# Four transformer blocks on eight cores: reciprocals and joins through PSUM, another order of loads and splits, fewer dummy products, a norm one product later

## What was changed

Six things change.

- Reciprocals in blocks 1 to 3: the reciprocal of the turned denominators is written in place in PSUM, and copied, broadcast, from PSUM to `rec_x`; before, it went to a small tile in SBUF and from there by a maximum of the tile with itself. The odd group of heads is scaled into PSUM and added from there to the even one; before, it was scaled in SBUF and added from there.
- Block 3's loads: w_1 and w_2 before w_o. GpSimd scales the distances of heads 6 and 8 before it splits the first piece of w_1, and stays one scaling further ahead.
- Dummies: `WARM_SHIFT` for block 2 goes from 5 to 2, `WARM_LAST` from 16 to 5.
- Block 2's second product for v moves into the attention's step 3, as in block 1.
- The MLPs of blocks 0 to 2: the second chunk's norm is turned, modulated and rounded after hidden tile 7 and not 6. In the second chunk's MLP, hidden tile 0 is split between two steps of the next norm's statistics.
- Block 0: k's second chunk is split before the first chunk's values are stored.

```diff
-WARM_SHIFT = 5
+WARM_SHIFT = {1: 5, 2: 2}
-WARM_LAST = 16
+WARM_LAST = 5
...
                 loads = [lambda: load_proj(l, 0), lambda: load_proj(l, 1), lambda: load_w1(l), lambda: load_w2(l)]
+                if l == LAST:
+                    loads = loads[2:] + loads[:2]
...
                     scale_dist(2)
                     scale_dist(4)
+                    scale_dist(6)
                     for m in range(F // D):
+                        scale_dist(8 + 2 * m)
                         split_w1(m)
-                        scale_dist(6 + 2 * m)
-                    scale_dist(14)
...
-                        keep_warm(TS[2 - l], WARM_SHIFT)
-                    if s == V1_AT and l == 1:
+                        keep_warm(TS[2 - l], WARM_SHIFT[l])
+                    if s == V1_AT:
                         project_v(l, 1)
...
                 for f in range(FT + LAGM):
                     if f < FT:
                         hidden(l, c, f)
+                    if c == 0 and l < LAST and f == FT - 1:
+                        turn_normed(l, 1, 1)
                     if f >= LAGM:
                         mlp_out(l, c, f - LAGM)
-                    if c == 0 and l < LAST and f == 6:
-                        turn_normed(l, 1, 1)
...
                     project_q(l, 1)
-                if l != 1:
+                else:
                     project_v(l, 1)
...
                     gelu(l, c, f)
-                    if c == 0 and l < LAST and f == 6:
+                    if c == 0 and l < LAST and f == FT - 1:
                         round_normed(l, 1, 1)
...
                 last.then_inc(S["stats_ready"], 1)
+                if between:
+                    between()
                 dve.wait_ge(S["stats_ready"], n)
...
-                V.reciprocal(rec[:, gg % 2, :, :], den).then_inc(S["rec_ready"], 1)
+                den = ps[:, W[1], 0:NC].rearrange("p (i j e) -> p i j e", i=CT, j=GH)[:, :, :, col:col + 1]
+                V.reciprocal(den, den).then_inc(S["rec_ready"], 1)
                 dve.wait_ge(S["rec_ready"], n)
-                TT(rec_x[:, gg % 2, :, :].rearrange("p i (j e) -> p i j e", j=GH)[:, :, :, own], wide, wide, ALU.max).then_inc(S["rec_spread"], 1)
+                V.tensor_copy(own_columns(gg), den.broadcast_to([P, CT, GH, HD])).then_inc(S["rec_spread"], 1)
...
-                if l < LAST:
+                if l < LAST and g % 2 == 0:
                     TT(o, o, r, ALU.mult).then_inc(S["out_normed"], 1)
+                elif l < LAST:
+
+                    TT(r, o, r, ALU.mult).then_inc(S["out_scaled"], 1)
+                    dve.wait_ge(S["out_scaled"], (group(l, gg)) // 2)
+                    TT(va[:, c, g - 1, :], va[:, c, g - 1, :], r, ALU.add).then_inc(S["out_normed"], 1)
...
-                    norm_stats(l + 1, 0, 0)
+                    norm_stats(l + 1, 0, 0, lambda: split_hidden(l, 1, 0))
                 for f in range(FT):
-                    split_hidden(l, c, f)
+                    if c == 0 and l < LAST and f == FT - 1:
+                        norm_mod(l, 1, 1, lambda: split_hidden(l, 0, FT - 1))
+                    elif c == 0 or f:
+                        split_hidden(l, c, f)
...
-                    if c == 0 and l < LAST and f == 6:
-                        norm_mod(l, 1, 1)
...
             split_q(0, 0)
+            split_k(0, 1)
             store_values(0, 0)
-            split_k(0, 1)
             split_q(0, 1)
```

More of the change, by code:

```diff
@@ L289, in blocks_kernel @@
                  "peak_ready max_cleared max_done max_joined shift_turned shift_kept shift_set scores_ready exp_done values_done out_taken "
-                 "dtr_ready rec_cleared rec_ready rec_spread spread_ready out_normed out_joined guard_ready "
+                 "dtr_ready rec_cleared rec_ready rec_spread spread_ready out_scaled out_normed guard_ready "
                  "proj_done x_added1 x_added2 x1_ready x2_ready hid_summed hid_rounded hid_split mlp_used "
@@ L411, in den_col @@
             return 0 if gg % 2 else HD
-        def pair(l, c, p):
-            return PAIRS * (2 * (l - 1) + c) + p + 1
         def k_head(l, i):
@@ L1019, in proj @@
                 else:
-                    pe.wait_ge(S["out_joined"], pair(l, c, PAIRS - 1))
+                    pe.wait_ge(S["out_normed"], group(l, c * G + G - 1))
                 if l == 0 and c:
@@ L1035, in proj_part @@
                         pe.wait_ge(S["ld_wo"], 16 + 128 * l)
-                pe.wait_ge(S["out_joined"], pair(l, 0, p))
+                pe.wait_ge(S["out_normed"], group(l, 2 * p + 1))
                 for i in range(CT):
@@ L1560, in set_gate, with norm_stats @@
                 TT(gates[:, r, :], gates[:, r, :], ps[:, bank, 0:D], ALU.add).then_inc(S["gates_set"], 1)
-            def norm_stats(l, which, c):
+            def norm_stats(l, which, c, between=None):
                 n = norm(l, which, c)
@@ L1737, in slot_free, with own_columns, spread_rec, reciprocals @@
                     dve.wait_ge(S["max_cleared"], 1)
-            def spread_rec(l, gg, den):
-                n = group(l, gg)
+            def own_columns(gg):
+                own = slice(HD, Q4) if gg % 2 else slice(0, HD)
+                return rec_x[:, gg % 2, :, :].rearrange("p i (j e) -> p i j e", j=GH)[:, :, :, own]
+            def spread_rec(g, den):
+                V.reciprocal(rec[:, g % 2, :, :], den).then_inc(S["rec_ready"], 1)
+                dve.wait_ge(S["rec_ready"], group(LAST, g))
+                wide = rec[:, g % 2, :, :].unsqueeze(3).broadcast_to([P, CT, GH, HD])
+                TT(own_columns(g), wide, wide, ALU.max).then_inc(S["rec_spread"], 1)
+            def reciprocals(l, gg):
+                n, col = group(l, gg), den_col(gg)
+                dve.wait_ge(S["dtr_ready"], n)
                 if n == 1:
                     dve.wait_ge(S["rec_cleared"], 1)
-                V.reciprocal(rec[:, gg % 2, :, :], den).then_inc(S["rec_ready"], 1)
+                den = ps[:, W[1], 0:NC].rearrange("p (i j e) -> p i j e", i=CT, j=GH)[:, :, :, col:col + 1]
+                V.reciprocal(den, den).then_inc(S["rec_ready"], 1)
                 dve.wait_ge(S["rec_ready"], n)
-                own = slice(HD, Q4) if gg % 2 else slice(0, HD)
-                wide = rec[:, gg % 2, :, :].unsqueeze(3).broadcast_to([P, CT, GH, HD])
-                TT(rec_x[:, gg % 2, :, :].rearrange("p i (j e) -> p i j e", j=GH)[:, :, :, own], wide, wide, ALU.max).then_inc(S["rec_spread"], 1)
-            def reciprocals(l, gg):
-                dve.wait_ge(S["dtr_ready"], group(l, gg))
-                spread_rec(l, gg, ps[:, W[1], 0:NC].rearrange("p (i j e) -> p i j e", i=CT, j=GH)[:, :, :, den_col(gg)])
+                V.tensor_copy(own_columns(gg), den.broadcast_to([P, CT, GH, HD])).then_inc(S["rec_spread"], 1)
             def normalise(l, gg):
@@ L1758, in normalise @@
                 r = ps[:, spread_bank(l, gg), 0:NC]
-                if l < LAST:
+                if l < LAST and g % 2 == 0:
                     TT(o, o, r, ALU.mult).then_inc(S["out_normed"], 1)
+                elif l < LAST:
+                    TT(r, o, r, ALU.mult).then_inc(S["out_scaled"], 1)
+                    dve.wait_ge(S["out_scaled"], (group(l, gg)) // 2)
+                    TT(va[:, c, g - 1, :], va[:, c, g - 1, :], r, ALU.add).then_inc(S["out_normed"], 1)
                 else:
-                    low = low32[:, gg % 2, :]
+                    low, at = low32[:, gg % 2, :], 5 * (g // 2) + 2 * (g % 2)
                     TT(o, o, r, ALU.mult).then_inc(S["guard_ready"], 1)
-                    dve.wait_ge(S["guard_ready"], 2 * gg + 1)
+                    dve.wait_ge(S["guard_ready"], at + 1)
                     TSC(low, o, 0.0, None, ALU.min).then_inc(S["guard_ready"], 1)
[L1767 to L1772, removed]
+                    dve.wait_ge(S["guard_ready"], at + 2)
+                    STT(out=o, in0=o, scalar=0.0, in1=low, op0=ALU.max, op1=ALU.add).then_inc(S["guard_ready" if g % 2 else "out_normed"], 1)
+                    if g % 2:
+                        dve.wait_ge(S["guard_ready"], at + 3)
+                        TT(va[:, c, g - 1, :], va[:, c, g - 1, :], o, ALU.add).then_inc(S["out_normed"], 1)
             def attention(l):
@@ L1838, in attention3 @@
                             dve.wait_ge(S["p3_ready"], GU * (g + 1))
-                            spread_rec(LAST, g, den3[:, :, GH * g:GH * (g + 1)])
+                            spread_rec(g, den3[:, :, GH * g:GH * (g + 1)])
                     u = s - LAG3T
```

## The computation

```
# blocks 1 and 2
x = x + gate1 * (softmax(q k' / 4) v) @ w_o
x = x + gate2 * (gelu(norm2(x) @ w_1 + b_1) @ w_2 + b_2)
# block 3
scores = q k' / 4 - torus_dist * torus_scale[head]
x = x + (softmax(scores) v) @ Wout
x = x + gelu(norm2(x) @ W1 + b1) @ W2 + b2
```

## Where the time went without the edit

| | before |
|---|---|
| time, median of 2 runs (lowest, highest) | 386.28 us (383.57, 388.99) |
| the profiled execution's own time | 384.85 us |
| its span on the slowest core | 383.1 us |
| TensorE busy | 350.5 us (91%) |
| VectorE busy | 259.1 us (68%) |
| ScalarE busy | 213.8 us (56%) |
| GpSimd busy | 157.0 us (41%) |
| dummy products (L738), records and busy | 206, 29.6 us |
| rec_x written by VectorE (L1748) | 20 times, median 392 ns |
| spans of the eight cores | 376.9 to 383.1 us |

### Profiler output for the unedited kernel

One profiled execution on the slowest core, in us unless ns is written; L12 is line 12 of the kernel. 1 busy time (PEld: TensorE's weight loads), 2 busy tenths in 40 slices (PEclk: granted clock), 3 DMA queues, 4 the chain that ended last, 5 costly groups with the idle time before them and its releaser, 6 DMA issues. The chain is left out here.

```text
span 383.1 us, 7434 instructions; the slowest of 8 cores (376.9 to 383.1 us)
## 1 busy us (share of the span) xinstructions
PE 350.5 (91%) x2746; PEld 282.9 (74%) x2746; DVE 259.1 (68%) x624; ACT 213.8 (56%) x449; POOL 157.0 (41%) x243
## 2 busy tenths in 40 slices
PE   7989899899999999999988999999999977798986
PEld 7578678898876765688987777755889964454776
DVE  3652675858998875377488898855575855699642
ACT  4643443622675758745543775767654347689162
POOL 2599464100029408462100159039070332998020
PEclk9999999999999999999998999999999999899999
DMA  7999359924133300000164044000000546000000
GB/s 162 308 275 331 121 116 216 208 76 118 48 120 115 102 35 0 2 2 1 43 180 124 15 142 163 1 4 2 5 2 0 155 120 223 0 2 0 3 2 27
DMA packets 15032, 34.20 MB, mean 89 GB/s; under 512 B 2234, under 2 KB 11259, under 8 KB 12940
## 3 DMA queue, kind: packets, MB, share of 16 engines
q1 hardware_dynamic: 14484, 33.26, 30.8%
q10 hardware_dynamic: 512, 0.46, 0.4%
HBM read 25.91 MB, written 0.28 MB: 68 GB/s over the span
## 5 line engine op out<-in xcount | busy, mean ns | idle before, releaser
L1347 ACT ACTIVATE probsT<-ps 128x512 f32<-128x512 f32 x128 | 73.6, 600 | 38.6 <-PE ps L975 35.2
L975 PE MATMUL ps<-q_ring,k_ring 128*128 128x256 f32 x256 | 55.2, 299 | 2.1 <-ACT probsT L1347 1.8
L588 POOL TENSOR_TENSOR rstd<-veps,neg_half 128x2 f32<-128x2 f32 x15 | 10.5, 703 | 111.7 <-DVE veps L1584 99.5
L975 PEld LDWEIGHTS ps<-q_ring,k_ring 128*128 128x128 f32 x256 | 42.0, 190 | 13.3 <-ACT probsT L1347 7.3
L1721 DVE TENSOR_REDUCE neg_max<-ps 128x1 f32<-128x512 f32 x64 | 41.2, 684 | 9.4 <-PE ps L922 9.4
L618 POOL TENSOR_TENSOR w_lo<-w,w_hi 128x256 fp32r<-128x256 f32 x64 | 47.2, 770 | 0.0
L1407 ACT ACTIVATE hid_hi<-ps,vec 128x256 fp32r<-128x256 f32 x56 | 26.7, 476 | 31.7 <-PE ps L1158 31.4
L1711 DVE TENSOR_REDUCE neg_part<-ps 128x2 f32<-128x512 f32 x64 | 40.1, 684 | 6.2 <-PE ps L913 6.2
L1851 DVE TENSOR_TENSOR hid_lo<-ps,hid_hi 128x256 fp32r<-128x256 f32 x56 | 23.2, 421 | 22.9 <-ACT ps L1408 22.9
L988 PE MATMUL ps<-probsT,v_aug 128*32 128x256 f32 x512 | 34.3, 385 | 0.0
L612 POOL CAST w_hi<-w 128x256 fp32r<-128x256 f32 x64 | 24.5, 429 | 22.6 <-DMA w<-in_w 22.6
(11 more groups left out here) (171 smaller groups left out, 832.2 us busy)
## 6 DMA issues: line engine op xcount, KB each, us to landing
w<-in_w SPq DMA_DIRECT2D x8, 1024.0 KB, 7.6
q_ring<-stage SPq DMA_DIRECT2D x29, 128.0 KB, 2.4
ada_rest<-in_ada_w SPq DMA_DIRECT2D x1, 3584.0 KB, 30.1
k_ring<-stage SPq DMA_DIRECT2D x22, 128.0 KB, 2.4
q_ring<-zeros_ones SPq DMA_DIRECT2D x5, 512.0 KB, 9.6
k_ring<-zeros_ones SPq DMA_DIRECT2D x5, 512.0 KB, 19.9
w_qkv<-in_wqkv SPq DMA_DIRECT2D x3, 768.0 KB, 5.5
rows<-in_rows SPq DMA_DIRECT2D x1, 1152.0 KB, 15.9
```

The source lines that it names most:

```text
L975: last = mm(ps[:, TS[u % 2], NC * j:NC * (j + 1)], k_ring[:, k_head(l, i), P * kt:P * (kt + 1)], q_ring[:, c, i, :], start=True, stop=True)
L1347: A(probsT[:, prob_tile(u), :], ps[:, TS[u % 2], :], ACT.Exp).then_inc(S["exp_done"], 1)
```

## Measured

Run time went down by 3.2%.

| | before | after |
|---|---|---|
| time, median (lowest, highest) | 385.8 us (383.57, 391.62), 10 runs | 373.45 us (372.08, 374.7), 11 runs |
| ratio to before | | 0.9677 (95% interval 0.9639 to 0.9716) |
| the profiled execution's own time | 384.85 us | 372.08 us |
| its span on the slowest core | 383.1 us | 370.3 us |
| spans of the eight cores | 376.9 to 383.1 us | 369.5 to 370.3 us |

The kernel became 3.2% faster, 12.35 us by the medians. The cores came together too. The view of the cores after: span and mean granted TensorE clock, and under them the medians of the two dies.

What follows compares the result with a forecast made beforehand. TensorE, busy 91%, was taken as the bound, leaving its idle time, dummy products and outside holdups; 4.0 + 2.3 + 1.6 + 1.4 + 0.8 + 0.2 = 10.3 us off 384.85 gives 374.6, stated as 376.0 us, range 372.0 to 381.0.

Steps and rivals of the forecast that it cites:

- The main cause: Block 3's attention: w_1 loaded first and head 6 scaled before any split remove 2.8 us idle and 1.2 us slow products, 4.0 us.
- The dummies ahead of block 3: In front of block 3's attention, 11 of 21 dummies go, 2.6 us, of which 2.3 counted, as the keys' loads land close behind.
- Block 0: TensorE's 1.8 us wait for the split of k's second chunk, behind a store awaiting a load; split first, -1.6 us.
- Block 2: v's second product leaves the path to the first shift and fills a 1.47 us wait; with three dummies fewer, -1.4 us together.
- The MLPs: Later norm in the MLPs and the split set between the statistics take bubbles of 0.3 to 0.5 us each, -0.8 in all.
- Reciprocals and joins through PSUM: In attentions where VectorE doesn't set the pace, they shorten VectorE steps: -0.2 us.
- The strongest way to slower: Fewer dummies drop TensorE's clock ahead of block 3's attention: 14.4 us more, about 389 us; slower by over 2%: 0.03.
- the discount from 374.6 to 376.0: Whole kernel: some of the 10.3 us gain will meet the next wait, so 376.0 us is said instead of 374.6.

## Review

### Why the prediction was right, and where it wasn't

The prediction said 376.0 us, in a range of 372.0 to 381.0, and named the terms that carried it; the kernel took 373.45. Its sum, 10.3 us before a discount, was 2 us short of the 12.35 measured. By the stretches of the middle core its terms gave 8.6 us, less than it said, and the time gained more because the slowest core did. That sum and time lie so near is in part luck.

**The main cause** is that in block 3's attention VectorE waited for the scaled distances of head 6, which stood on GpSimd behind a split of w_1, whose load came late: 2.0 to 3.0 us on seven cores and 4.68 on the slowest. With both the load's place and GpSimd's order put back the kernel took 381.85 us, 8.4 more than the changed kernel, and VectorE waited 3.3 to 6.4 us. The prediction named this mechanism and gave it 4.0 us, and that is the term that it mis-sized. It priced the idle time and the slow products of one core. On that core the stage from the first maximum on took 51.9 us and takes 46.4 now, 5.5 less; on the middle core it went from 48.55 to 45.6, 2.95 less. It also took the two new orders as one remedy. They are two, and each nearly does alone: with the loads put back alone the kernel took 374.12 us, with GpSimd's order put back alone 374.06, and the stage lost 1.2 and 1.05 us.

**The dummies ahead of block 3**, eleven fewer, were given 2.3 us, and the stretch gave 2.1. Put back alone they cost 2.1 us there, and 1.8 us of the whole span on the four cores whose clock stayed at full in block 0. What the sum missed is that this term depends on the first. With block 3's old orders and few dummies, the way from block 2's end to the attention's residual took 62.95 us, against 61.8 in the kernel before with all dummies: an earlier start only lengthened the wait for a load that came no sooner. Adding the two as if each stood alone came out near the truth only because both were in the change.

**Block 0.** The split of k's second chunk ahead of the store was given 1.6 us. TensorE's wait for this split was 0.4 us on four cores before and 1.3 to 3.2 on the others, by when the load of rows landed; now it is 0.4 on all. The middle core won 0.5 us by the end of block 0's attention. The core with the 3.2 us wait got there at 52.7 us, against 45.9 to 47.3 for all cores now: it had the lower clock from 27 to 33 us besides, which no core of the changed kernel shows there. So the term gave little on most cores and more than 1.6 on the late ones. With this part put back alone the kernel took 375.1 us, 1.7 more, but with an interval that overlaps the changed kernel's, and with a lower clock in block 0 on the slowest core. That the 1.6 was the right size isn't shown.

**Block 2.** With v's second product moved and three dummies fewer it was given 1.4 us, and the medians say 1.1. The agreement is luck, and the way there was not the predicted one: v's product did not fill TensorE's 1.47 us wait for a maximum, which is in the trace after as it was. The product no longer stands in front of scores of the first pass, and the first shifted scores came 0.7 to 1.0 us earlier on cores at the full clock; but where the clock was full in both kernels the whole stretch won only 0.2 us (86.4 and 86.2). The rest of the 1.1 is a fall of the clock for 3.4 us, which four of eight cores showed there before (stretch 87.9 to 88.4 us) and one shows after (87.15). Whether the change made these falls fewer isn't shown.

**The MLPs** with the norm one product later were given 0.8 us and gave 1.9: 0.4 in block 0, 1.3 in block 1, 0.2 in block 2. The prediction counted gaps of 0.3 to 0.5 us; in block 1 TensorE had waited 0.86 us for z and 0.52 for a hidden part. Put back alone, this part cost 3.1 us, 2.0 of them in these places; the rest lies with a lower clock in block 0 in that execution.

**Reciprocals and joins through PSUM** were given 0.2 us. Each write of the spread tile fell from 392 to 292 ns, and block 1's attention, where nothing else changed, moved by 0.05 us: VectorE wasn't what ended last there.

**The strongest way to slower** that the prediction named was a clock that stays low behind fewer dummies. It did fall, to 0.53, but for 3.5 us and on four of eight cores, in a part of the stage where VectorE was busy throughout (3.50 of 3.50 us) and ScalarE nearly so (3.16). The stage took 45.4 to 46.4 us on these cores and 45.1 to 46.0 on the others, 45.6 by the median of all, and 45.3 with the dummies put back. And the discount from 374.6 to 376.0, for gains that would meet the next wait, went the wrong way: the spread of the cores fell too. Between fastest and slowest core it was 6.7 us in the kernel before (median of eight runs on one chip; 9.2 in six on another) and 2.2 in the changed one.

### What to carry to other kernels

Read a wait on every core, not only on the one shown: a wait for a load differs from core to core (2.0 to 4.7 us here), and the time is that of the worst. In an in-order queue, work that hangs on a load belongs behind work that doesn't, wherever the second has a consumer waiting; that takes most of the cost out of the load's lateness, and so does an earlier issue alone (374.06 and 374.12 us here, against 373.45 with both). A start made earlier pays only if the load that the stage waits for moves with it. And before a stretch's gain is put down to an edit, compare cores with the same granted clock: of block 2's 1.1 us, 0.2 were left so.

### What the runs showed of the hardware

The issue of many small loads takes its time on the issuing queue: eight w_o loads of 32 KB kept w_1's load back by 5.27 us, and w_1 itself landed 9.0 us behind its own issue on the slowest core, 6.3 to 7.5 on the others. Issued behind w_1 and w_2, the same eight loads took longer, 8.28 us on the slowest core of the changed kernel and 6.4 to 9.3 over all. The Trainium skill, DMA: Bandwidth & Descriptors, "Issuing engines are not separate DMA queues", says that starting DMAs from several engines saves only the time that the sequencer needs to initiate them, "which is usually small relative to the DMA itself". Here the trace shows 0.66 us for each of the eight. One such issue is small beside w_1's 9.0 us, but all eight stood ahead of it, and their 5.27 us are over half of that: in this case the measurement decides, and the issue time was not small.

The granted clock fell in both kernels, at other places and not on every core: in block 3 to 0.67 behind a 2.79 us wait on one core before, to 0.53 behind three idle pieces of 0.55 to 0.78 us on one core after and likewise on three more, while the other four had such pieces too and kept the full clock. At the lower level four turns took 1.05 us where they took 0.60 at full clock. What a fall costs depends on the place: in block 3, where VectorE was busy throughout, 0.3 us; in block 2, where TensorE was busy throughout (3.60 of 3.60 us), 3.4 us at the lower level went with 1.9 us more before (88.3 against 86.4) and 1.0 after (87.15 against 86.2).
